# Local attention on one core: turned probabilities as the stationary operand of the value products, and the softmax division after them

**Trace summary.** How to read it: one execution, slowest core, us unless ns; L and a number is a source line. 1 busy time by engine, 2 the same in 40 slices (tenths; PEclk the granted TensorE clock), 3 DMA queues, 4 the chain that set the end, 5 groups by cost and what they waited for, 6 DMA issues and landing times. The chain is left out here.

```text
span 8267.7 us, 195355 instructions
## 1 busy us (share of the span) xinstructions
PE 6813.9 (82%) x78857; PEld 4375.0 (53%) x79050; DVE 4478.5 (54%) x6888; ACT 3816.9 (46%) x7771; POOL 2039.5 (25%) x814
## 2 busy tenths in 40 slices
PE   8997997777788788888888887888788877779676
PEld 4555664555566466646655664666466534345333
DVE  4442114444666466656655664666466556444676
ACT  5553334333445444444454444444444556522455
POOL 2231001111344144324423441444144200000111
PEclk9998997776899999999999999999899988889888
DMA  0000000000100000100000000000000000000000
GB/s 26 0 0 21 0 0 4 0 0 0 32 19 21 23 19 20 27 15 19 20 24 19 19 20 22 20 21 19 23 20 19 14 4 0 5 16 0 8 0 10
DMA packets 64965, 113.31 MB, mean 14 GB/s; under 512 B 21816, under 2 KB 23360, under 8 KB 63304
## 3 DMA queue, kind: packets, MB, share of 16 engines
q1 hardware_dynamic: 64848, 111.60, 4.9%
HBM read 33.93 MB, written 2.10 MB: 4 GB/s over the span
## 5 line engine op out<-in xcount | busy, mean ns | idle before, releaser
L1636 POOL TENSOR_TENSOR ffn_m<-ffn_m 128x1024 f32<-128x1024 f32 x384 | 1078.7, 2809 | 2738.1 <-DVE ffn_m L1670 2738.1
L1320 PE MATMUL ffn_p_ps<-ffn_wa,ffn_xs 128*128 128x512 f32 x1536 | 772.1, 626 | 240.0 <-ACT ffn_xs L1506 137.6
L1668 DVE TENSOR_TENSOR ffn_m<-ffn_p_ps,ffn_tab 128x1024 f32<-128x1024 f32 x384 | 470.2, 1225 | 731.9 <-ACT ffn_sq L1512 731.9
L1384 PE MATMUL ffn_o_ps<-ffn_pt,ffn_va 64*64 64x32 f32 x15360 | 812.9, 229 | 0.0
L1519 ACT ACTIVATE ffn_lnr<-ffn_ss,ffn_tiny 128x16 f32<-128x16 f32 x384 | 118.1, 308 | 1427.9 <-DVE ffn_ss L1675 1427.9
L1384 PEld LDWEIGHTS ffn_o_ps<-ffn_pt,ffn_va 64*64 64x64 f32 x15360 | 709.3, 146 | 1.6
L1342 PE MATMUL ffn_g_ps<-ident,ffn_qr 128*128 128x128 f32 x3072 | 478.6, 290 | 189.7 <-ACT ffn_va L1539 186.6
L1384 PE MATMUL ffn_o_ps<-ffn_pt,ffn_vb 64*64 64x32 f32 x9216 | 629.5, 229 | 0.0
L433 ACT ACTIVATE attn_e<-attn_st_ps 128x512 f32<-128x512 f32 x768 | 416.8, 595 | 424.3 <-PE attn_st_ps L353 422.4
L1342 PEld LDWEIGHTS ffn_g_ps<-ident,ffn_qr 128*128 128x128 f32 x3072 | 356.3, 148 | 417.7 <-issue 297.0
L1641 POOL TENSOR_TENSOR ffn_e<-ffn_e,ffn_rden 128x1024 f32<-128x1024 f32 x192 | 525.2, 2735 | 129.5 <-DVE ffn_rden L1697 129.5
(11 more groups left out here) (267 smaller groups left out, 13178.6 us busy)
## 6 DMA issues: line engine op xcount, KB each, us to landing
ffn_vb<-ffn_va SPq DMA_DIRECT2D x1152, 64.0 KB, 2.0
ffn_wa<-f_wa SPq DMA_DIRECT2D x6, 2176.0 KB, 8.7
ffn_w<-f_w SPq DMA_DIRECT2D x3, 2048.0 KB
ffn_wm<-f_wm SPq DMA_DIRECT2D x6, 580.5 KB, 3.8
x_res<-x_t SPq DMA_DIRECT2D x1, 2048.0 KB
out_t<-x_res SPq DMA_DIRECT2D x1, 2048.0 KB
ffn_w<-f_w SPq DMA_DIRECT2D x1, 1024.0 KB
load_raw<-c_bf SPq DMA_DIRECT2D x1, 964.0 KB
```

Of the source, the lines that this page charges most:

```text
L1320: mm = pe.matmul(p_ps[:, b, :], xs[:, par * 128:par * 128 + 128], w_qk[:, 2 * kind + b, :], start=True, stop=True)
L1384: mm = pe.matmul(o_ps[rows(p), hp // 4, k * 128 + 32 * j:k * 128 + 32 * j + 32], block_of[j][rows(p), hp * DH:hp * DH + DH], pt[rows(p), h ...
L1636: pool.tensor_tensor(m1[:, kind, :], m1[:, kind, :], m2[:, kind, :], ALU.add).then_inc(sem["summed"], 1)
L1668: ve.tensor_tensor(heads(m1[:, kind, :]), both(p_ps), tb(0, 0, DH), ALU.mult)
```

**Starting point.**

- time, median of 3: 8248.15 us (8248.14 to 8265.2)
- the profiled execution: its time, its span: 8269.44 us, 8267.7 us
- busy in the span: PE 82%, VectorE 54%, ScalarE 46%, GpSimd 25%
- granted TensorE clock, mean of the span: 0.904 of full speed
- first and last scaling of queries or keys in the local stage: 2096.3 and 6533.2 us
- `open_values` of three tiles in turn (L1374): 4000.33, 4020.51, 4041.36 us
- granted clock, 4000 to 4020 and 4020 to 4040 us: 1.00 and 0.83
- the same, 4140 to 4200 us, in three stretches of 20 us: 1.00, 1.00, 1.00
- one transposition of queries or keys (L1342), mean: 290 ns
- one value product's matmul (L1384), two to each product, mean: 229 ns, weight load 146 ns

**Computes.**

```python
def l2norm(t):
    return t / jnp.maximum(jnp.linalg.norm(t, axis=-1, keepdims=True), 1e-12)

def attn_layer(x, Wqkv, qs, ksc, Wo):
    q, k, v = jnp.split(x @ Wqkv, 3, -1)          # then split into heads
    q, k = l2norm(q) * qs, l2norm(k) * ksc
    q = q * cos * scale + rotate_half(q) * sin * scale
    k = k * cos * inv + rotate_half(k) * sin * inv
    # each window of 32 queries sees its own 32 keys and the 32 before
    sim = jnp.einsum('bhwie,bhwje->bhwij', bq, bk2) * QK_SCALE
    sim = jnp.where(mask, -jnp.finfo(sim.dtype).max, sim)
    attn = jax.nn.softmax(sim, -1)
    out = jnp.einsum('bhwij,bhwje->bhwie', attn, bv2)
    return out.transpose(0, 2, 1, 3).reshape(b, n, INNER) @ Wo

for i in range(DEPTH):                            # DEPTH = 6
    x = attn_layer(shift_tokens(x), ...) + x
    x = ffn_layer(shift_tokens(x), ...) + x
```

**Change tried.** The turned probabilities become the stationary operand (64x32) and the values move (64 columns), so a result of the value products has tokens on the partitions. They go in undivided. VectorE divides by the softmax's sum when it empties `o_ps` into the new tile `on`; TensorE then transposes `on` (eight transpositions, `turn_out`) into the banks of `g_ps`, once the turned queries have left them, and ScalarE copies these to `ot` for the output projection. The turned keys now wait for these copies. GpSimd no longer divides the probabilities; it scales the queries instead, after a small VectorE operation that caps their inverse norms (`cap_queries`), while VectorE goes on scaling the keys. ScalarE shifts the next sequence before it empties the turned queries, not after the turned keys. The declarations of tiles and semaphores, the first and last tile of a layer and lines that only pass an argument are left out below.

```diff
-            def turn(n, r):
+            def turn(n, r, prev):
 
                 if r % 2 == 0:
-                    pe.wait_ge(sem["qr_ready"], START + n * 2 + r // 2 + 1)
+                    pe.wait_ge(sem["qr_ready" if r else "q_ready"], START + n + 1)
                 if r < 2:
                     pe.wait_ge(sem["v_kept"], START + n * 2 + r + 1)
+                elif prev:
+                    pe.wait_ge(sem["ot_kept"], START + n * 2 + r - 5)
                 else:
                     pe.wait_ge(sem["t_kept"], START + n * 4 + r - 1)
                 for k in range(4):
                     at = (r % 2) * 512 + k * 128
                     mm = pe.transpose(g_ps[:, r % 2, k * 128:k * 128 + 128], qr[:, r // 2, at:at + 128], ident[:, :])
                 mm.then_inc(sem["t_done"], 1)
...
+            def turn_out(n, turned):
+
+                pe.wait_ge(sem["on_ready"], START + n + 1)
+                for r in range(2):
+                    pe.wait_ge(sem["t_kept"], START + turned + r)
+                    for k in range(4):
+                        mm = pe.transpose(g_ps[:, r, k * 128:k * 128 + 128],
+                                          on[:, 4 * r + k, :, :].rearrange("q p c -> q (p c)"), ident[:, :])
+                    mm.then_inc(sem["ot_done"], 1)
...
             def turn_probs(n, par, turned):
 
                 pe.wait_ge(sem["t_kept"], START + turned * 4)
-                pe.wait_ge(sem["p_ready"], START + n + 1)
...
-                for phase in range(2):
-                    for k in range(4):
-                        for j in range(4):
-                            for p in (0, 1) if phase == 0 else (1, 0):
-                                hp = k + 4 * (phase ^ p)
-                                mm = pe.matmul(o_ps[rows(p), hp // 4, k * 128 + 32 * j:k * 128 + 32 * j + 32],
-                                               block_of[j][rows(p), hp * DH:hp * DH + DH], pt[rows(p), hp, 32 * j:32 * j + 32],
-                                               start=True, stop=True)
+                for hp in range(NB):
+                    for j in range(4):
+                        for p in range(2):
+                            mm = pe.matmul(o_ps[32 * j:32 * j + 32, p, hp * DH:hp * DH + DH], pt[rows(p), hp, 32 * j:32 * j + 32],
+                                           block_of[j][rows(p), hp * DH:hp * DH + DH], start=True, stop=True)
                 mm.then_inc(sem["pv_done"], 1)
...
+                    turn(n + 1, 0, prev)
+                    turn(n + 1, 1, prev)
                 if prev:
+                    turn_out(n - 1, n * 4 + 5 if nxt else n * 4 + 3)
                     out_proj(n - 1, (0, 1, 2, 3))
                 if nxt:
-                    turn(n + 1, 2)
+                    turn(n + 1, 2, prev)
                 if prev:
                     out_proj(n - 1, (4, 5, 6, 7))
                 if nxt:
-                    turn(n + 1, 3)
+                    turn(n + 1, 3, prev)
...
-                act.wait_ge(sem["qr_ready"], START + n * 2)
+                act.wait_ge(sem["qr_ready" if kind else "rn_capped"], START + n)
...
-                    act.wait_ge(sem["pv_done"], START + n + 1)
+                    act.wait_ge(sem["ot_done"], START + n * 2 + r + 1)
                     act.wait_ge(sem["out_y"], START + n)
-                    act.activation(ot[:, 4 * r:4 * r + 4, :].rearrange("p i t -> p (i t)"), o_ps[:, r, :], ACT.Copy).then_inc(sem["ot_kept"], 1)
...
+                if next_sequence is not None:
+                    shift_sequence(next_sequence)
+                if nxt:
+                    keep_turned(n + 1, 1 - par, (0, 1))
                 if prev:
                     keep_out(n - 1)
                 if nxt:
-                    keep_turned(n + 1, 1 - par, range(4))
-                if next_sequence is not None:
-                    shift_sequence(next_sequence)
+                    keep_turned(n + 1, 1 - par, (2, 3))
...
+            def scale_queries(n):
+                pool.wait_ge(sem["summed"], START + n * 2 + 1)
+                pool.wait_ge(sem["rn_capped"], START + n + 1)
+                pool.wait_ge(sem["t_done"], START + n * 4)
+                pool.tensor_tensor(heads(qr[:, 0, :]), heads(m1[:, 0, :]), rn[:, 0, :].unsqueeze(2).to_broadcast([128, HEADS, DH]), ALU.mult).then_inc(sem["q_ready"], 1)
+
+            with pool.Fori(0, DEPTH * NTS) as n:
+                add_rotated(n, 0)
+                scale_queries(n)
+                add_rotated(n, 1)
...
+            def cap_queries(n):
+                ve.wait_ge(sem["rn_ready"], START + n * 2 + 1)
+                ve.tensor_scalar(rn[:, 0, :], rn[:, 0, :], 8e12, None, ALU.min).then_inc(sem["rn_capped"], 1)
...
+            def scale_keys(n):
+                ve.wait_ge(sem["summed"], START + n * 2 + 2)
+                ve.wait_ge(sem["rn_ready"], START + n * 2 + 2)
                 ve.wait_ge(sem["t_done"], START + n * 4)
-                ve.scalar_tensor_tensor(heads(qr[:, kind, :]), rn[:, kind, :].unsqueeze(2).to_broadcast([128, HEADS, DH]),
-                                        1e12 if kind else 8e12, heads(m1[:, kind, :]), ALU.min, ALU.mult).then_inc(sem["qr_ready"], 1)
+                ve.scalar_tensor_tensor(heads(qr[:, 1, :]), rn[:, 1, :].unsqueeze(2).to_broadcast([128, HEADS, DH]),
+                                        1e12, heads(m1[:, 1, :]), ALU.min, ALU.mult).then_inc(sem["qr_ready"], 1)
...
+            def divide(n, par):
+                ve.wait_ge(sem["pv_done"], START + n + 1)
+                ve.wait_ge(sem["rden_ready"], START + n + 1)
+                ve.wait_ge(sem["ot_done"], START + n * 2)
+                ve.tensor_tensor(on[:, :, :, :].rearrange("q i p c -> q p i c"), o_ps[:, :, :].rearrange("q p (i c) -> q p i c", c=DH),
+                                 rden[:, par, :, :].rearrange("q i p -> q p i").unsqueeze(3).to_broadcast([128, 2, NB, DH]),
+                                 ALU.mult).then_inc(sem["on_ready"], 1)
...
+                    cap_queries(n + 1)
                     rotate(n + 1, 1 - par, 1)
-                    scale_rows(n + 1, 0)
+                if prev:
+                    divide(n - 1, 1 - par)
+                if nxt:
                     square_sums(n + 1, 1)
                 invert(n, par)
                 if nxt:
-                    scale_rows(n + 1, 1)
+                    scale_keys(n + 1)
                 if prev:
                     add_out_proj(n - 1, at - 1)
```

More of the change, by code:

```diff
@@ L1247, in local_stage @@
         qt, kt = s.sb("qt", [128, NB, 128]), s.sb("kt", [128, NB, SEQ])
-        top, den, rden = (s.sb(n, [128, HEADS]) for n in ("top", "den", "rden"))
+        top, den = s.sb("top", [128, HEADS]), s.sb("den", [128, HEADS])
+        rden = s.sb("rden", [128, 2, NB, 2])
         sim, e = s.sb("sim", [128, 1024]), s.sb("e", [128, 2, NB, 2, DH])
         pt, ot = s.sb("pt", [128, NB, 128]), s.sb("ot", [128, NB, 128])
+        on = s.sb("on", [128, NB, 2, DH])
         va, vb = s.sb("va", [128, 2, 2, 512]), s.sb("vb", [128, 2, 2, 512])
@@ L1257, in local_stage @@
             "loaded", "zeroed", "attn_w", "mlp_w", "tab_ready", "xs_ready", "proj_done", "squared", "m_ready", "ss_ready",
-            "norm_ln", "rn_ready", "summed", "qr_ready", "t_done", "t_kept", "v_done", "v_kept", "vb_even", "vb_odd",
-            "s_done", "max_ready", "sim_ready", "e_ready", "den_ready", "rden_ready", "p_ready", "pt_done", "pt_kept",
-            "pv_done", "ot_kept", "out_y", "y_added",
+            "norm_ln", "rn_ready", "rn_capped", "summed", "q_ready", "qr_ready", "t_done", "t_kept", "v_done", "v_kept", "vb_even", "vb_odd",
+            "s_done", "max_ready", "sim_ready", "e_ready", "den_ready", "rden_ready", "pt_done", "pt_kept",
+            "pv_done", "on_ready", "ot_done", "ot_kept", "out_y", "y_added",
             "mean_done", "centred", "sqx_ready", "var_done", "ln_done", "rstd_ready", "xg_step",
@@ L1361, in turn_probs @@
                 pe.wait_ge(sem["t_kept"], START + turned * 4)
-                pe.wait_ge(sem["p_ready"], START + n + 1)
+                pe.wait_ge(sem["e_ready"], START + n + 1)
                 for r in range(2):
@@ L1422, in attend @@
                         project_values(n + 1, 1 - par, lambda c: pe.wait_ge(sem["t_kept"], START + n * 4 + c + 3))
-                    turn(n + 1, 0)
-                    turn(n + 1, 1)
+                    turn(n + 1, 0, prev)
+                    turn(n + 1, 1, prev)
                 if prev:
+                    turn_out(n - 1, n * 4 + 5 if nxt else n * 4 + 3)
                     out_proj(n - 1, (0, 1, 2, 3))
                 if nxt:
-                    turn(n + 1, 2)
+                    turn(n + 1, 2, prev)
                 if prev:
@@ L1467, in _ @@
                 for r in range(4):
-                    turn(n0, r)
+                    turn(n0, r, False)
                 attend(d, n0, 0, 0, False, True)
@@ L1477, in _ @@
                 value_products(n0 + NTS - 1, 1)
```

(25 more changed lines are left out.)

**Estimate beforehand.** It took a chain through several engines to bound a round. A pair of rounds loses 0.8 us, times 96 pairs 77 us, plus some 45 us for a quarter of the pairs: 8370 us predicted, range 8200 to 8600.

**Effect.** Run time went up by 3.6%.

The changed kernel takes 8555.83 us (median of 4 runs, 8535.28 to 8566.93) where the kernel before takes 8252.67 us: a ratio of 1.0362, 95% interval 1.0339 to 1.0385. It is slower, by more than twice what was forecast.

A forecast was written before the change was run, and what follows sets the result against it.

The forecast's parts named there:

- The shorter value products gain nothing in a round at full clock: From value products' opening to turned queries: the products lie off the path inside 6.94 us, so no gain at full clock.
- In rounds with slow clock they gain 1.9 us: Same stretch at granted clock 0.83: the value products lie on the path, so it shrinks from 8.88 to 6.94 us.
- a quarter of the pairs: Pairs whose rounds ran at full clock before: they gain nothing and lose 1.7 us, some 45 us more.
- Transpositions and copies behind the turned queries lengthen the tail: Before the next projection: eight transpositions (1.06 us) and copies (1.08 us) added; it starts about 13.5 us after opening when shifted, otherwise 12.6.
- The forecast's loss of 1.7 us for a round at full clock: Loss claimed for rounds that ran at full clock before, which gain nothing from the shorter value products.
- If slow clock falls on the longer tail, more is lost: Stretch from turned queries to next projection: slow clock there would add to the loss; no size given.
- The strongest way to the other side: Transpositions and copies hide behind the output projection, tail grows 0.5 us only, a pair gains 1.1 us: 8140 us; faster had chance 0.2.

**Why the prediction was right about the direction and wrong about the size.**

The main cause of the measured outcome is TensorE's clock. The change made the value products so short that TensorE stood idle for 3.48 us just ahead of the tail of each round, the stretch from the turned queries to the next projection; the granted clock fell there to the lower of its two levels (1.2 of 2.4 GHz) for part of every tail, 0.69 of full speed in the mean where it had been 0.99. With only that idle stretch filled by three matmuls that nobody reads, the clock stayed at 1.00 in all 174 whole rounds of the trace and the changed kernel took 8316.1 us, 0.44% over the kernel before (8276.7 us in that series) instead of 3.62%.

The account of a mean round (174 whole rounds in each trace), which went from 20.09 to 21.68 us: the head, from the opening of the value products to the turned queries, gave 0.67 us (7.61 to 6.94); slow clock that had reached into the tail before gave 0.15; the longer chain in the tail cost 1.15; the clock in it 1.23; all else 0.03. The sum is +1.59 us, times 174 some 276 us, beside 265.8 us between the two profiled spans. The clock's 1.23 is the largest term: without it the round would have lost 0.36 us (20.09 to 20.45, as with the idle stretch filled).

Point by point:

- *The shorter value products gain nothing in a round at full clock, since the turned queries wait for ScalarE's copy of the values, which waits for VectorE's square sums.* Right: from the opening of the value products to the turned queries it was 6.94 us at full clock before, and it is 6.94 us after, although the products went from 3.8 to 1.4 us. With the new products alone (not turned back) and the idle stretch filled, a round takes the same 18.42 us without a shift and 20.18 with one as the kernel before at full clock.
- *In rounds with slow clock they gain 1.9 us.* Right in size (8.87 to 6.94 us), and nearly in number, which is in part luck: the forecast took every second round for slow, but for a quarter of the pairs, so 72 of 192, from two rounds and a few stretches. In the whole trace before it is 60 of 174, of either kind (31 with a shift, 29 without), and the mean gain is 0.67 us. In these rounds the clock fell in the middle of the value products, with TensorE at work; why stays open.
- *Transpositions and copies behind the turned queries lengthen the tail.* Right as a mechanism; nearly right in size without a shift, too high with one. At full clock, with the idle stretch filled, a tail without a shift is 5.42 us (forecast 5.7) and one with a shift 5.85 (forecast 6.6), against 3.68 and 5.34 in a kernel that has the old tail, the new products (not turned back) and the idle stretch filled in the same way. The difference is 1.74 us without a shift and only 0.51 with one. A shift adds 0.43 us to the new tail and added 1.66 to the old, where it came last; so moving it up is likely to be what paid for part of the chain, though it was not run alone. The forecast's loss of 1.7 us for a round at full clock stands in no row: its 5.7 us of tail less the 3.68 that such a round takes without a shift makes 2.0, and 1.74 was measured.
- *If slow clock falls on the longer tail, more is lost.* This is the step that failed. It was named as an accident, given no price, and the sum left it out. It was a consequence of the change. The numbers were at hand: a head of 6.94 us that stays and products of about 1.5 us in the forecast, a value projection of 1.94 us in the trace before; they leave about 3.5 us idle, and the tail starts right behind. It treated that freed time as neutral. The price is 1.23 us a round; between the changed kernel with and without the filling the ratios to before differ by 1.0362 - 1.0044 = 3.2%, where the whole forecast was 1.5%. The forecast's own sum was too high, not too low, for what it did count: 122 us over 192 rounds, 0.6 us a round, where the kernel with the idle stretch filled lost 0.36 us a round and 39 us in all. The term left out was larger than the whole forecast.
- That the shorter products suffice to bring the clock down, without the new tail, was shown with the products alone in the kernel before: 0.63% slower (0.46 to 0.80%), a mean tail of 5.65 us at a clock of 0.79. The clock fell there in 111 of 174 tails, and in all 174 of the changed kernel, so how often it falls depends on the rest of the round too. With three matmuls in the idle stretch as well, the same kernel was 1.92% faster than before, at a clock of 1.00. Both leave out the turning back of the products, so this is no gain to be had as it stands.
- *The strongest way to the other side, a tail that grows by 0.5 us only.* It holds for the rounds with a shift at full clock (0.51 us), but not for those without one (1.74), and the clock took more than that back. By its own terms a pair would have gained about 0.9 us there (1.9 less twice 0.5), not 1.1.

The Trainium skill's page "TensorE: Matmul & The Clock Gate", section "HAM oscillation — how this bites in real kernels", tells of a kernel whose batches of matmuls are shorter than the wait for data after them, so that each batch starts on the slow clock, and advises a loop order that keeps TensorE on the fast one. The trace of the changed kernel agrees: before the change the wait ahead of the turned queries was 1.04 us and eight transpositions took 1.06 us, after it the wait was 3.48 us and they took 1.94. With the new products alone the same wait, 3.49 us, was followed by the slow clock in 111 of 174 rounds only.

What stays open: why the clock held in the other 63 rounds, and whether a reordering could fill the idle stretch with work of the kernel's own. The first no run shows, the second was not tried.

**What to carry to other kernels.**

Where an engine's work is shortened but its next step waits for another engine, ask what stands right behind the new idle stretch and at which clock it will run: here the saving of 2.4 us of TensorE time inside a wait gave 0.67 us of head, all of it in rounds that had been on the slow clock, and took 1.23 us of tail. Price the clock as a term of the sum, from rows of the same work at both levels, and look how many rounds of the whole trace are slow, not one pair. A few matmuls into a free PSUM bank are a cheap test of whether a slow stretch is slow for the clock or for its chain.

**What was not expected of the hardware.**

GpSimd works faster in the changed kernel on the same shapes: its operations keep their number, but its busy time falls from 2039.5 to 1702.4 us. Count, and shortest, median and longest duration in ns, before (the sum of the rotated halves, then the division of the probabilities):

```profile
L1636 POOL TENSOR_TENSOR ffn_m<-ffn_m x384: 2342/2804/3279, 2090.2 to 6529.7; 128x1024 f32<-128x1024 f32 x192
```

```profile
L1641 POOL TENSOR_TENSOR ffn_e<-ffn_e,ffn_rden x192: 1899/2762/2767, 2118.6 to 6545.1; 128x1024 f32<-128x1024 f32 x192
```

and after (the sums, then the queries' scaling, also a product of 1024 columns with 16 spread ones):

```profile
L1652 POOL TENSOR_TENSOR ffn_m<-ffn_m x384: 2338/2347/2357, 2092.0 to 6798.6; 128x1024 f32<-128x1024 f32 x192
```

```profile
L1658 POOL TENSOR_TENSOR ffn_qr<-ffn_m,ffn_rn x192: 1900/1904/1906, 2094.6 to 6796.0; 128x1024 f32<-128x1024 f32 x192
```

In the kernel before with the new value products alone and the idle stretch filled, the long ones of both kinds begin beside VectorE's scaling of queries or keys, which reads two tensors from SBUF:

```profile
3999.08 1.21 DVE L1682 SCALAR_TENSOR_TENSOR ffn_qr<-ffn_rn,ffn_m 128x1024 f32<-128x1024 f32 x1
...
3999.24 3.27 POOL L1637 TENSOR_TENSOR ffn_m<-ffn_m 128x1024 f32<-128x1024 f32 x1 [3.85 <-DVE ffn_m L1671]
...
4002.75 1.17 DVE L1682 SCALAR_TENSOR_TENSOR ffn_qr<-ffn_rn,ffn_m 128x1024 f32<-128x1024 f32 x1
4002.91 2.76 POOL L1642 TENSOR_TENSOR ffn_e<-ffn_e,ffn_rden 128x1024 f32<-128x1024 f32 x1 [0.41 <-DVE ffn_rden L1698]
```

Beside it they are some 0.9 us longer (3.27 against 2.35, 2.76 against 1.90); in the changed kernel neither runs beside it. The whole traces bear it out: in the kernel before, the 192 sums and 186 divisions that overlap VectorE's scaling took at least 3.25 and 2.76 us, the 192 and 6 that do not took at most 2.36 and 1.90; in the changed kernel none of the 576 overlaps it, though they run beside VectorE's other operations. It was not tested by a run of its own. The Trainium skill's "GPSIMD Engine Reference" says in the table of its section "1. Specifications" that GpSimd shares its SBUF interfaces with VectorE, and contends with VectorE's instructions that have two SBUF inputs. These rows agree. It cost next to nothing here: VectorE waited 6.6 us in all for GpSimd's sums in the kernel before.
